# A quad of gates in both attention phases, and fewer VectorE instructions around the running maxima

## The diff under test

`EARLY = (0, 2)`: quad 0 is computed and stored in the first attention phase, quad 2 in the second, and the message phase computes only quads 1 and 3 (`LATER`). The attributes that the first phase now reads are the copies in DRAM, so the copy is restructured: four chunks of 2048 edges and a remainder are copied and waited for before the first turn, and one more chunk in each turn; where the edges came sorted, the copy goes to a spare region (`away`). The message phase loads two stored quads and eight attribute blocks a turn where it had one and twelve, and the order of its matmuls, activations and additions is changed. On VectorE the attention loses about eleven small instructions a turn and gets a few others: pairs are merged, tables made once (`joint`, `taken`) stand in for per-turn work, two more small matmuls form the keep factors on TensorE, and the first addition of a turn is one multiplication and one addition over all heads where it was four instructions.

```diff
+EARLY = (0, 2)
+LATER = (1, 3)
@@ attend
-    TABLES = 6
+    TABLES = 7
...
+            sp.wait_ge(M.attr_up, 16)
+            if attr is not None:
...
+                for n in range(AHEAD):
+                    copy(away + n * CHUNK, slice(n * CHUNK, n * CHUNK + CHUNK), first_copied)
+                if done < S.E:
+                    sp.dma_start(M.attr_all[bass.ds(away + done, S.E - done), :], attr[done:S.E, :]).then_inc(first_copied, 16)
+                sp.wait_ge(first_copied, 16 * (AHEAD + (done < S.E)))
...
+            attributes(0, 0)
+            attributes(1, 1)
...
+                if copies:
+                    copy(away + (i * CHUNK + AHEAD * CHUNK), bass.ds(i * CHUNK + AHEAD * CHUNK, CHUNK), attr_copied[p])
@@ TensorE
-                hold(pe, shrunk_up, i + 1, passed_pe)
-                pe.matmul(keep_p, K.ones[:, :], shrink[:, :], start=True, stop=True).then_inc(keep_in, 1)
+                hold(pe, shrink_up, i + 1, passed_pe)
+                pe.wait_ge(hot_up, 4 * i + 1)
+                pe.matmul(keep_p, K.ones[:, :], K.every[0:1, 0:H], start=True, stop=False)
+                pe.matmul(keep_p, hot[0:1, p, 0, :], taken[:, p, :], start=False, stop=False)
+                pe.matmul(keep_p, hot[0:1, p, 0, :], shrink[:, :], start=False, stop=True).then_inc(keep_in, 1)
@@ VectorE
-                link.run(dve.tensor_scalar(through[:, 0, :], goes_on[:, p, 1:U + 1], -1.0, BIG, ALU.add, ALU.mult))
-                dve.tensor_tensor(through[:, 1, :], through[:, 0, :], alike[:, p, :], ALU.add)
+                dve.tensor_tensor(through[:, :], joint[:, p, 1:U + 1], alike[:, p, :], ALU.add)
...
-                dve.tensor_scalar(ends[:, 0, :], K.visit_of[:, :], run[:, P - 1:P], None, ALU.mult)
-                dve.tensor_scalar(ends[:, 1, :], K.visit_of[:, :], top[:, 0:1], None, ALU.mult).then_inc(ends_up, 1)
+                dve.tensor_tensor(ends[:, :, :], K.visit_of[:, :].unsqueeze(1).broadcast_to([R, 2, U]),
+                                  maxima[:, P - 1:P + 1].unsqueeze(2).broadcast_to([R, 2, U]), ALU.mult).then_inc(ends_up, 1)
...
-                link.run(dve.tensor_copy(last[:, :], carry[:, U:U + 1]))
-                dve.tensor_copy(carry[:, 0:1], last[:, :])
+                dve.tensor_copy(around[:, p, 0, 0:1], last)
...
-                dve.wait_ge(shrink_up, i + 1)
-                dve.tensor_copy(shrink[:, H:2 * H], goes_on[0:1, p, 0:1].broadcast_to([1, H]))
-                dve.tensor_scalar(shrink[:, 0:H], shrink[:, 0:H], goes_on[0:1, p, 0:1], None, ALU.mult).then_inc(shrunk_up, 1)
-                yield
-
-                link.run(dve.tensor_copy(first_n[:, :], hotT[:, 0, 0:1]))
                 dve.wait_ge(keep_in, i + 1)
-                dve.tensor_scalar(other[:, :], keep_p[:, H:2 * H], first_n[:, 0:1], -1.0, ALU.mult, ALU.mult)
-                link.run(dve.tensor_scalar(same[:, :], keep_p[:, 0:H], first_n[:, 0:1], None, ALU.mult))
-                dve.scalar_tensor_tensor(keep[:, p, :], other[:, :], 1.0, same[:, :], ALU.add, ALU.add).then_inc(keep_up, 1)
+                dve.tensor_copy(keep[:, p, :], keep_p).then_inc(keep_up, 1)
...
                 if u == 0:
-                    for h in range(H):
-                        s = acc[:, bass.ds(t * ROW + h * HW, HW)]
-                        ins = dve.scalar_tensor_tensor(s, s, keep[:, p, h:h + 1], psP[:, u % BANKS, h * HW:h * HW + HW],
-                                                       ALU.mult, ALU.add)
+                    kept = acc[:, bass.ds(t * ROW, ROW)].rearrange("q (h d) -> q h d", d=HW)
+                    dve.tensor_tensor(kept, kept, keep[:, p, :].unsqueeze(2).broadcast_to([P, H, HW]), ALU.mult).then_inc(scaled, 1)
+                    dve.wait_ge(scaled, i + 1)
@@ pass_messages
-    OWN = U // Q - 1
+    OWN = len(LATER)
...
-        rbf = sb("rbf", [P, 2, U - Q, NR])
-        early = sb("early", [P, 2, Q, F])
+        rbf = sb("rbf", [P, 2, OWN * Q, NR])
+        early = sb("early", [P, 2, len(EARLY), Q, F])
@@ pass_messages, TensorE
-                        if n1:
-                            second(n1.number, 0, n1.slot)
                         pe.wait_ge(hot_up, q + 1)
                         sums(q, p, s, 0)
                         if n2:
                             first(n2.number)
                         if n1:
+                            second(n1.number, 0, n1.slot)
+                        sums(q, p, s, 1)
+                        if n1:
                             second(n1.number, 1, n1.slot)
-                        sums(q, p, s, 1)
@@ the order of the phases
-        attend(nc, S, K, M, er3, acc, 1, attr)
         sort_attributes(nc, S, K, M, attr)
+        attend(nc, S, K, M, er3, acc, 1, (V1, b1, V2, b2), attr)
...
-        attend(nc, S, K, M, er3, acc, 2, gates=(V1, b1, V2, b2))
+        attend(nc, S, K, M, er3, acc, 2, (V1, b1, V2, b2))
```

More of the change, by code:

```diff
@@ L433, in visit_tables @@
         alike = sb("alike", [P, NC])
+        taken = sb("taken", [P, NC, H])
+        joint = sb("joint", [P, NC])
         local_t = sb("local_t", [P, V])
@@ L562, in _ @@
             link.run(dve.tensor_copy(same0[:, :], same[:, :, 0]))
+            dve.tensor_scalar(taken[:, :, :], same0[:, :].unsqueeze(2).broadcast_to([P, NC, H]), -1.0, None, ALU.mult)
+            dve.tensor_scalar(joint[:, :], same0[:, :], -1.0, BIG, ALU.add, ALU.mult)
             link.run(dve.tensor_scalar(same[:, :, :], same[:, :, :], -1.0, BIG, ALU.add, ALU.mult))
@@ L1001, in _, with attend @@
             split_rows(dve, link, er, rest, er3)
-def attend(nc, S, K, M, er3, acc, layer, attr=None, gates=None):
+def attend(nc, S, K, M, er3, acc, layer, gates, attr=None):
     NI = S.NI
-    TABLES = 6
+    TABLES = 7
     with ExitStack() as ctx:
@@ L1026, in attend @@
         er = sb("er", [P, R])
-        run = sb("run", [R, P])
-        top = sb("top", [R, P])
+        maxima = sb("maxima", [R, 2 * P])
+        run, top = maxima[:, 0:P], maxima[:, P:2 * P]
         ends = sb("ends", [R, 2, U])
-        last = sb("last", [H, 1])
-        carry = sb("carry", [H, U + 1])
         back = sb("back", [H, U + 1])
-        around = sb("around", [H, 2, U])
-        through = sb("through", [H, 2, U])
+        around = sb("around", [H, 2, 2, U + 1])
+        through = sb("through", [H, U])
         spread = sb("spread", [R, 2, U])
@@ L1042, in attend @@
         old = sb("old", [1, 3, H])
[L1043 to L1046, removed]
+        shrink = sb("shrink", [1, H])
         keep = sb("keep", [P, 2, H])
@@ L1060, in attend @@
              "summed", "added", "dve_linked"))
-        ready, weighed_dve = sem("ready"), sem("weighed_dve")
+        ready, weighed_dve, scaled = sem("ready"), sem("weighed_dve"), sem("scaled")
         passed_pe, passed_pool = sem("passed_pe"), sem("passed_pool")
[L1063 to L1083, removed]
@@ new lines, in attend @@
+        rbf = sb("rbf", [P, 2, QUAD, NR])
+        rbfT = sb("rbfT", [P, 2 * P])
+        hidden = sb("hidden", [P, 2, QUAD * P])
+        gate = sb("gate", [P, 2, QUAD, F])
+        V1 = sb("V1", [P, F])
+        V2 = sb("V2", [P, 2, F])
+        b1 = sb("b1", [P, 2])
+        b2 = sb("b2", [3, F])
+        b2_3 = sb("b2_3", [3, F], BF16)
+        b2_wide = sb("b2_wide", [P, F], BF16)
+        ones_wide = sb("ones_wide", [P, P], BF16)
+        part = sb("part", [3, F], BF16)
+        rest = hot[0:3, 0, 0:4, :].rearrange("p (a b) c -> p a (b c)", a=2)
@@ new lines, in attend @@
+        psH = ps("psH", [P, 2, 512])
+        (gate_weights_up, gate_turned, gate_rbfT_up, gate_hidden_in, gate_hidden_up, gate_in, gates_up, bias_linked,
+         passed_gate) = (sem(n) for n in (
+             "gate_weights_up", "gate_turned", "gate_rbfT_up", "gate_hidden_in", "gate_hidden_up", "gate_in", "gates_up",
+             "bias_linked", "passed_gate"))
+        rbf_up = [sem(f"rbf_up{p}") for p in range(2)]
+        gate_stored = [sem(f"gate_stored{p}") for p in range(2)]
+        attr_copied, first_copied = [sem(f"attr_copied{p}") for p in range(2)], sem("first_copied")
@@ L1119, in _ @@
             tables(1, 1)
[L1120 to L1132, removed]
@@ L1133, in _ @@
-            with sp.Fori(0, NI // 2) as j:
-                for p in range(2):
[L1135 to L1150, removed]
@@ L1151, in _ @@
-            if attr is not None and NI * S.share < S.E:
-                sp.dma_start(M.attr[NI * S.share:S.E, :], attr[NI * S.share:S.E, :]).then_inc(M.attr_up, 16)
+            V1_d, b1_d, V2_d, b2_d = gates
+            blocks = [sp.alloc_register(f"sp{layer}_block{v}") for v in range(QUAD)]
+            for n in range(2):
+                sp.dma_start(V1[n * NR:n * NR + NR, :], V1_d).then_inc(gate_weights_up, 16)
+            sp.dma_start(V2[:, :, :], V2_d.rearrange("(k p) f -> p k f", p=P)).then_inc(gate_weights_up, 16)
@@ new lines, in _, with copy @@
+            sp.dma_start(b1[:, :].unsqueeze(2), b1_d.rearrange("(k p o) -> p k o", p=P, o=1), allow_slow_non_contiguous=True)\
```

(153 more changed lines are left out.)

79 lines of the change are left out of this document (44 added, 35 removed).

## The computation

```python
def gat_conv(h, src, dst, W, al, ar, residual):          # twice
    feat = (h @ W).reshape(N, H, D)
    el = jnp.sum(feat * al, axis=-1)
    er = jnp.sum(feat * ar, axis=-1)
    e = leaky_relu(el[src] + er[dst], 0.2)
    ex = jnp.exp(e - segment_max(e, dst)[dst])
    a = ex / segment_sum(ex, dst)[dst]
    rst = segment_sum(feat[src] * a[:, :, None], dst)
    ...
    return elu(rst)
...
gate = sigmoid(silu(rbf @ W1 + b1) @ W2 + b2)            # [200000, 64] -> 256 -> 256
aggr = segment_sum(gate * h[src], dst)
x = x + h + silu(concatenate([h, aggr]) @ U1 + c1) @ U2 + c2
```

## Where the time went without the edit

| quantity | before |
|---|---|
| time, median of 3 | 8424.54 us |
| profiled execution: its own time / span | 8438.46 / 8436.7 us |
| PE, DVE, ACT, POOL busy, share of the span | 78%, 69%, 51%, 63% |
| granted TensorE clock, mean | 0.858 |
| gathers, two attention phases (L1171) | 3392, median 946 ns |
| gathers, message phase (L1714) | 1696, median 947 ns |
| `attend_rbfT` copies, first and last start | 2879.5 and 5130.5 us |
| `messages_rbfT` copies, first and last start | 5471.6 and 8057.5 us |

### Its profile

How to read it: one execution, slowest core, us unless ns; L and a number is a source line. 1 busy time by engine, 2 the same in 40 slices (tenths; PEclk the granted TensorE clock), 3 DMA queues, 4 the chain that set the end, 5 groups by cost and what they waited for, 6 DMA issues and landing times. The chain is left out here.

```text
span 8436.7 us, 163589 instructions
## 1 busy us (share of the span) xinstructions
PE 6571.9 (78%) x31396; PEld 4607.8 (55%) x31397; DVE 5832.4 (69%) x16875; ACT 4308.1 (51%) x14006; POOL 5350.7 (63%) x5301
## 2 busy tenths in 40 slices
PE   0578787887777588888888883099999999999989
PEld 0444444444444455555555552077777777777778
DVE  4577777777777677787777777766666666666633
ACT  0455555555554477777778875433333333333322
POOL 1277777777774577777777773266666666666620
PEclk9866767667777788988888896599999999999999
DMA  3455555555554455555555556544444444444433
GB/s 61 136 147 153 150 152 151 153 151 153 152 150 144 143 154 154 155 154 153 155 153 155 156 152 176 170 122 120 124 120 124 121 124 121 124 121 123 121 109 109
DMA packets 783293, 1173.56 MB, mean 139 GB/s; under 512 B 455137, under 2 KB 544658, under 8 KB 781540
## 3 DMA queue, kind: packets, MB, share of 16 engines
q0 software_dynamic: 266736, 753.44, 32.4%
q1 hardware_dynamic: 516420, 419.47, 16.9%
q10 hardware_dynamic: 80, 0.02, 0.0%
HBM read 1032.44 MB, written 192.74 MB: 145 GB/s over the span
## 5 line engine op out<-in xcount | busy, mean ns | idle before, releaser
L1171 POOL DMA_INDIRECT attend_G<-table,attend_index x3392 | 3412.7, 1006 | 1198.2 <-issue 871.7
L1220 PE MATMUL attend_psP<-attend_G,attend_hot 128*128 128x260 f32 x6656 | 2603.2, 511 | 357.1 <-DVE all_acc L1427 135.7
L1313 ACT ACTIVATE attend_G<-attend_G 128x64 f32<-128x64 f32 x9984 | 2427.1, 336 | 6.8
L1714 POOL DMA_INDIRECT messages_G<-h,messages_index x1696 | 1783.5, 1052 | 856.3 <-PE messages_psP L1768 439.6
L1220 PEld LDWEIGHTS attend_psP<-attend_G,attend_hot 128*128 128x128 f32 x6656 | 1379.1, 238 | 974.9 <-DVE all_acc L1427 394.8
L1427 DVE TENSOR_TENSOR all_acc<-all_acc,attend_psP 128x260 f32 x3120 | 1307.3, 419 | 180.4 <-PE attend_psP L1220 68.6
L1760 PE MATMUL messages_psG<-messages_W,messages_hidden 128*128 128x256 f32 x4992 | 1251.9, 380 | 0.0
L1760 PEld LDWEIGHTS messages_psG<-messages_W,messages_hidden 128*128 128x128 f32 x4992 | 855.0, 191 | 163.9 <-issue 0.3
L1805 ACT ACTIVATE messages_gate<-messages_psG 128x512 f32<-128x512 f32 x624 | 372.6, 597 | 1056.9 <-PE messages_psG L1760 1056.9
L1852 DVE SCALAR_TENSOR_TENSOR messages_G<-messages_gate,messages_G 128x512 f32<-128x512 f32 x624 | 431.9, 692 | 634.7 <-ACT messages_gate L1805 633.2
L1870 DVE TENSOR_TENSOR all_acc<-all_acc,messages_psP 128x256 f32 x1664 | 696.5, 419 | 247.4 <-DVE messages_G L1852 85.7
(11 more groups left out here) (253 smaller groups left out, 7759.8 us busy)
## 6 DMA issues: line engine op xcount, KB each, us to landing
attend_local_b<-local_row SPq DMA_DIRECT2D x212, 512.0 KB
attend_G<-table,attend_index POOLq DMA_INDIRECT x3392
gates<-attend_gate SPq DMA_DIRECT2D x106, 512.0 KB
messages_early<-gates SPq DMA_DIRECT2D x106, 512.0 KB
attr<-in_edge_attr_dram SPq DMA_DIRECT2D x104, 480.0 KB
messages_rbf<-attr SPq DMA_DIRECT2D x1272, 32.0 KB
messages_G<-h,messages_index POOLq DMA_INDIRECT x1696
table<-project_row POOLq DMA_DIRECT2D x48, 520.0 KB, 3.7
```

The lines of the kernel that those rows point to most:

```text
L1171: pool.indirect_dma_start(G[:, p, u, :], None, M.table, bass.IndirectOffsetOnAxis(index[:, p, u:u + 1], 0))\
L1220: pe.matmul(psP[:, u % BANKS, 0:ROW], hot[:, p, u, :], G[:, p, u, :], start=True, stop=True).then_inc(summed, 1)
L1313: ins = act.activation(row, row, ACT.Copy, scale=G[:, p, u, h * HW + D:h * HW + HW])
L1714: pool.indirect_dma_start(G[:, p, u, :], None, M.h3, bass.IndirectOffsetOnAxis(index[:, p, u:u + 1], 0))\
```

## A guess before measuring

It took TensorE to bound the message phase, GpSimd next, and attention to run at GpSimd's rate already. Sum: 8425 - 350 + 40 - 30 + 30 = about 8110 us, range 8010 to 8230 us.

## On the chip

New time over old: 0.9899, so faster.

The changed kernel takes 8340.89 us (median of 4, 8326.05 to 8346.59), the kernel before 8429.85 us beside it: a ratio of 0.9899, 95% interval 0.9872 to 0.9926. It is faster by 1.0%, where 3.7% was forecast.

What follows compares the result with a forecast made beforehand.

Steps and rivals of the forecast that it cites:

- the gain in the message phase: Message phase: with two quads left, GpSimd limits at about 21.5 us a turn, saving 3.4 us a turn, 350 us.
- the attention part of the sum: Both attention phases: +40 us in the first and -30 us in the second.
- +40 us for the added quad in the first phase: First attention phase: comes near the second's pace, about +0.4 us a turn, +40 us.
- -30 us for fewer VectorE instructions in the second: Second attention phase: VectorE loses roughly 2 us of work a turn, counted as 0.3 us a turn, -30 us.
- The copies before the first turn: Before the first turn: copying 2.9 MB of attributes adds about 30 us.
- The rival, a granted clock that stays at 0.70: First attention phase: PE rises from 16.6 to over 25 us a turn, costing about 450 us; slower kernel 0.03.

Runs made afterwards that it cites:

- only the gates part of the change: Kernel before plus quads 0 and 2 in the attention phases, the new attribute copy and message phase; attention's VectorE code and keep matmul as before: 8247.55 us.

## Afterwards

### Why the prediction was wrong

The forecast was 8110 us, the measured time is 8340.89. The mechanism of the gain in the message phase was right. The step that failed is the attention part of the sum, +40 us for the added quad in the first phase and -30 us for fewer VectorE instructions in the second: by the traces the two phases grew by 170 and 71 us. The prediction priced what was added and removed, and not where it left the rest in the order of the turn; two costs of order, not of load, were missed.

- *The message phase is bound by TensorE, a quad less lets it run at GpSimd's rate of about 21.5 us a turn, -350 us.* Right: TensorE's busy time fell from 23.1 to 18.4 us a turn (about 18 forecast), the turn from 24.8 to 21.69 us, the phase by 343 us, and the gathers' wait for TensorE from 413.6 us in 2500 us to 103.2 us in 2100 us.
- *The second attention phase gains 30 us from fewer VectorE instructions.* Wrong in sign: the removed instructions were costed by their durations alone. The kernel deals out VectorE's preparation of the next turn, in steps, by a fixed list of places in the turn. Removing one step moved the last one, the read of the keep factors (by which a turn's first addition scales the old sums), from behind addition 14 to behind addition 12, while TensorE produces them behind its sum 15 (both counted from 0). VectorE waited 0.99 us a turn, the last quarter of the next turn's one-hot matrices, which stands behind it, came late, and TensorE idled 1.6 us at the turn boundary. The turn rose from 21.79 to 22.50 us. With the step put back, and nothing else, it fell to 21.26 us and the kernel to 8211.28 us; the same slip made alone in the kernel before cost it 2.0% (8586.44 against 8427.93 us). The VectorE saving itself is real, 0.49 us a turn where 0.3 was forecast: the second phase takes 21.26 us with the new code and the step put back, against 21.75 us with only the gates part of the change. VectorE's busy time fell by 1.1 us a turn in that phase (17.2 to 16.1), and not by the roughly 2 us of the forecast.
- *The first attention phase comes near the second's pace, +40 us.* Too small: it took 170 us more, 1.63 us a turn. Two limits coincide there. One is the early keep step. The other is the 512 KB attribute copy, which the change issues behind the store of the gates, 3.8 us ahead of the next load of the gather's indices; once the keep step is put back, GpSimd waits 69.1 us for indices in 2000 us (16.9 us in the changed kernel), and the turn is still 22.71 us. With the step put back and the copy issued earlier in the turn, with the same traffic, the turn is 21.58 us, 0.53 us above the kernel before, where 0.4 was forecast. With all copies ahead of the phase it is 21.28 us, so an early copy costs only 0.30 us a turn. Each mend alone gives the first phase little (+0.03 and -0.27 us a turn).
- *The copies before the first turn add 30 us.* Too large: they are issued from 396.5 us, the loads that wait for them go at 409.9 us, and the first turn's preparation ends (`attend_diff`) at 443.9 us, against 441.4 before. From the lists to there it is 57.9 us, against 53.6 before, so at most about 4 us came of them; GpSimd makes the first gathers from 388.85 us on beside them.
- *The rival, a granted clock that stays at 0.70.* It did not happen: with the quad in the first phase the granted clock there is 0.85, and TensorE's busy time rose from 16.6 to 19.7 us a turn, not to over 25. (A quad of 5.1 us at a clock of 0.70 gives 16.6 + 7.3 = 23.9 us before its bias matmuls and transposes, so over 25 was on the high side.) In the second phase it is 0.86 against 0.90 before, with more idle time for TensorE at the turn boundary; with the keep step back it is 0.91. So the lower clock came and went with the stall; what it cost by itself was not separated.

The main cause of the measured outcome: the message phase gained 343 us by one quad less, and the attention phases lost 241 us, nearly all of it through two misplaced steps, an early read of the keep factors and a late bulk copy. Moving both took the kernel from 8340.89 to 8095.96 us, by 245 us (each was timed beside the kernel before: ratios 0.9899 and 0.9607), and 230 us of that show in the attention phases of the two traces. That this is near the forecast of 8110 us is not luck: by its trace the message phase is then 340 us below the kernel before (350 forecast), the first attention phase 53 us above it (40), and the second 42 us below it (30); only the 30 us for the first copies are missing. What was not tried is whether the new first addition (multiply, then add) or the two added keep matmuls cost anything by themselves; with the rest of the new VectorE code they are a gain, the 0.49 us above.

### What to carry to other kernels

Where work is dealt out to fixed slots (a list of places in a loop, a generator of steps), removing one item moves all later ones: compare the order of each consumer with that of its producer on the other engine, and not only the sum of durations. Where a bulk DMA and a small urgent load go out from the same engine, look at which is issued first; here, with the keep step in its old place, the same 512 KB cost 1.13 us a turn more behind the gate store than early in the turn. And when two limits lie at nearly the same turn, an experiment that mends one shows almost nothing, which does not clear it.

### What the runs showed of the hardware

In the first attention phase the added quad raised the granted TensorE clock from 0.70 to 0.85 of full speed (0.88 with only the gates part of the change, 0.91 with both faults mended); its two levels are 1.2 and 2.4 GHz, so these are mixtures. The sums through the one-hot matrices are a fixed amount of work, 6656 matmuls over both attention phases. They kept TensorE busy for 2603.2 us before and 2342.1 us after, with overlaps counted once; one took 511 ns in mean before and 468 ns after. In the first phase TensorE's busy time rose by 3.1 us a turn for the added quad, where a quad holds it for 5.1 us and more in the message phase, at a clock of 1.00. So part of the added TensorE work was paid for by the faster clock that came with it.

On the sync engine's queue the distance of a bulk copy from a small load behind it matters. With a 512 KB copy 2.7 us ahead of it, an 8 KB load let its gather start 6.6 us after its issue, and the gathers idled 69.1 us for such loads in 2000 us; with the copy 13.3 us ahead it was 2.4 us.
